# Deferring eight tables of a recommendation model's last half-step, with filler products on TensorE

## The chip, the cores and the metric

One Trainium2 chip, one core. The metric is the device time of one launch, in microseconds; shorter is better.

## The reference, cut to what matters

A batch of 2048 samples. Each has 13 dense features, which go through a bottom network of three layers to a vector of 64, and 26 table indices, each of which fetches a row of 64 numbers. The 27 vectors are multiplied with each other, and the 351 products and the dense vector go through a top network.

```python
x = jax.nn.relu(dense @ Wb0 + bb0)            # 13 -> 512
x = jax.nn.relu(x @ Wb1 + bb1)                # -> 256
d = jax.nn.relu(x @ Wb2 + bb2)                # -> 64
sp = emb[jnp.arange(NUM_TABLES)[None, :], sparse_idx]     # 26 tables of 12500 x 64
T = jnp.concatenate([sp, d[:, None, :]], axis=1)          # [2048, 27, 64]
Z = jnp.einsum('bnd,bmd->bnm', T, T)
li, lj = np.tril_indices(NUM_TABLES + 1, -1)
inter = Z[:, li, lj]                                      # 351 pairs
h = jnp.concatenate([d, inter], axis=1)
h = jax.nn.relu(h @ Wt0 + bt0)                # 415 -> 512
h = jax.nn.relu(h @ Wt1 + bt1)                # -> 256
p = jax.nn.sigmoid(h @ Wt2 + bt2)
```

## The kernel before

The batch is worked in 8 steps of 256 samples, each step in two halves of 128. GpSimd gathers the rows of 25 tables with indirect DMAs of 128 rows (50 in a step), and the rows of the 26th table are fetched one by one: 128 small DMAs in a step on SyncE's queue for one half and 128 on ScalarE's queue for the other. TensorE turns the gathered rows in runs of four tables (the seventh run has two), VectorE or ScalarE spreads them from PSUM into vecs_st, and TensorE then makes the products of each sample (the function gram). VectorE transposes the products in blocks, they are packed and turned once more, and the top network follows, for all steps but the last beside the turning of the next step's rows. In the last step the halves are gathered and multiplied one after the other (turn_last, gram_last), ScalarE takes a part of the spreading, and the top network of the second half stands at the very end. ScalarE executes in order, so its work of the last step comes behind its 1024 fetches.

Of the kernel before, what the change touches and what calls it, by code (L numbers as in the profile page):

```python
# [31 lines left out]
ACT = mybir.ActivationFunctionType  # L32
# [4 lines left out]
P = 128  # L37
# [3 lines left out]
DIM = 64  # L41
# [42 lines left out]

def top_row_order():
# [13 lines left out]
def build(nc, x, idx, fetch_idx, emb, wb0, bb0, wb1, bb1, wb2, bb2, wt0, wt1, bt1, wt2, bt2, out):  # L99
# [3 lines left out]
    with ExitStack() as ctx:  # L103
        def sb(name, shape, dt=F32):
            return ctx.enter_context(nc.sbuf_tensor(name, shape, dt))
# [11 lines left out]
        wt0_sb = sb("wt0_sb", [P, PAIR_TILES + 1, T0])  # L117
        wt1_sb = sb("wt1_sb", [P, T0 // P, T1])
# [10 lines left out]
        idx_raw = sb("idx_raw", [P, STEPS * STEP_COLS], I32)  # L129
        idx_neg = sb("idx_neg", [P, STEPS * STEP_COLS], I32)  # L130
        idx_base = sb("idx_base", [P, STEPS * STEP_COLS], I32)
        idx_row = sb("idx_row", [P, STEPS * STEP_COLS], I32)
# [17 lines left out]
        feat_t = sb("feat_t", [PAIR_ROWS, 2, PAIR_TILES, P])  # L150
        ht0_t = sb("ht0_t", [P, T0 // P, P])
# [24 lines left out]
        rows_landed_last = [[sem(f"rows_landed_last{h}_{r}") for r in range(NR)] for h in range(2)]  # L176
        rows_turned = sem("rows_turned")
# [55 lines left out]
        def turned_half(h, r):  # L233

            first, n = RUNS[r]
            part = slice(DIM * h, DIM * (h + 1))
            return (vecs_st[part, :, first:first + n].rearrange("p c t -> p t c"),
                    ps_turn[(h * NR + r) % 2][part, 0:n, :])
# [16 lines left out]

        block = ctx.enter_context(nc.Block())

        @block.sync
        def _(sp):
# [6 lines left out]
            sp.dma_start(wt0_sb[:, :, :], wt0.rearrange("k p n -> p k n")).then_inc(top_loaded, 16)  # L266
            sp.dma_start(wt1_sb[:, :, :], wt1.rearrange("(k p) n -> p k n", p=P)).then_inc(top_loaded, 16)
# [17 lines left out]
        def _(pool):  # L285
            nc.gpsimd.iota(idx_base[:, :], [[0, STEPS], [VOCAB, FETCHED], [0, 2]], base=0,
# [33 lines left out]
            for h in range(2):  # L320
                for staged, lo, hi in parts:
                    if h == 0:
                        begin(STEPS - 1, staged, hi)
                    for r in range(lo, hi):
                        first = RUNS[r][0]
                        for t in range(first, first + GATHERED[r]):
                            gather(t, h, rows_landed_last[h][r])

        @block.tensor
        def _(pe):  # L330
# [37 lines left out]
            def turn_last(h, r):  # L368

                first, n = RUNS[r]  # L370
                k = h * NR + r
# [8 lines left out]
                for j in range(n):  # L380
                    turned = nc.tensor.transpose(ps_turn[k % 2][0:cols, j, :], rows[:, first + j, 0:cols], ident[:, :])  # L381
                turned.then_inc(rows_turned, 1)
# [19 lines left out]

            def gram_last(h):
# [3 lines left out]
                pe.wait_ge(vecs_act, (NR * (h + 1) + 1) // 2)  # L407
                pe.wait_ge(vecs_dve, i * NR + NR * (h + 1) // 2)
                if h == 0:
                    pe.wait_ge(d_placed, STEPS)  # L410
                else:

                    pe.wait_ge(gram_turned, i * 4 + 2)
                part = slice(DIM * h, DIM * (h + 1))
                for u in range(2):
                    for g in range(HALF):
                        for v in range(4):
# [5 lines left out]
                summed.then_inc(gram_summed, 1)  # L423

# [8 lines left out]
            def top_0_d(i, u, m):  # L433
# [3 lines left out]
                if m == 0 and u == 1:  # L437
# [3 lines left out]
                                 d_t[:, u, :], start=True, stop=False)  # L441

            def top_0_pairs(i, u, m):

                for k in range(PAIR_TILES):
                    summed = nc.tensor.matmul(top_0_blocks(u, m // 2)[:, m % 2, :],  # L446
                                              wt0_sb[0:PAIR_ROWS, k, m * P:(m + 1) * P],
                                              feat_t[:, u, k, :], start=False, stop=(k == PAIR_TILES - 1))
                if m % 2 == 1:
                    summed.then_inc(t0_summed, 1)  # L450

            def top_0(i, u, blocks=range(T0 // P), begun=False):

                for m in blocks:
                    if m > 0 or not begun:
                        top_0_d(i, u, m)
# [96 lines left out]
            pe.wait_ge(top_loaded, 16 * 5)  # L553
# [5 lines left out]
        def _(act):  # L559
# [351 lines left out]
```

## Time and profile before

| what | value |
|---|---|
| time, median of 3 | 879.4 us (878.5 to 880.58) |
| the profiled execution: its own time | 887.19 us |
| the profiled execution: span | 885.2 us |
| busy: TensorE / weight loads | 303.7 / 219.9 us |
| busy: VectorE / ScalarE / GpSimd | 243.5 / 13.7 / 379.7 us |
| chain that ended last | ScalarE's queue 58%, issue 35%, TensorE 5% |
| mean granted TensorE clock | 0.627 |

Times in the rows are microseconds from the start of the span, with durations in microseconds unless marked ns. The chain is followed back from the last instruction, at each step to what released it. "Busy" is the time in which an engine executed; a clock of 1.00 is full speed, 2.4 GHz, and 0.50 is half of it.

### The profile page before, as it was taken

The numbers are of one execution on the slowest core, as the hardware profiler recorded it, in microseconds if no ns is written. First come the engines' busy times: TensorE is split into PE (matmuls) and PEld (weight loads), VectorE is DVE, ScalarE is ACT, GpSimd is POOL, SyncE is SP. The second block draws the span as 40 slices with busy tenths as digits, with TensorE's granted clock in tenths as the row PEclk, the third lists the DMA queues.
The fourth block names the chain that finished last, engine by engine and source line by source line (L and its number), as shares of the span: only waits on it lengthen the run. The fifth ranks groups of instructions, "written<-read, shape, count | busy, mean of one in ns | idle before, by whom it ended". The sixth has DMA issues, their size and how long they took to land.

```text
span 885.2 us, 12271 instructions
## 1 busy us (share of the span) xinstructions
PE 303.7 (34%) x3370; PEld 219.9 (25%) x3370; DVE 243.5 (28%) x375; ACT 13.7 (2%) x23; POOL 379.7 (43%) x406
## 2 busy tenths in 40 slices
PE   4637603181104500164012700137000821115676
PEld 1213201070004400163002600126000710004565
DVE  5114504073203701046021900228200732003121
ACT  0000000000000000000000000000000000000211
POOL 6770671606770273703772075431774052750000
PEclk9757955586555855558555955558555775557668
DMA  5430230202430031301331033110332021320000
GB/s 137 27 27 5 23 26 5 25 4 22 27 27 5 11 26 13 25 5 14 26 27 11 3 27 21 15 14 5 28 27 18 2 20 11 27 20 2 1 2 3
DMA packets 19969, 16.90 MB, mean 19 GB/s; under 512 B 11683, under 2 KB 12972, under 8 KB 19897
## 3 DMA queue, kind: packets, MB, share of 16 engines
q0 software_dynamic: 12800, 13.13, 19.0%
q1 hardware_dynamic: 4378, 2.68, 1.1%
q10 hardware_dynamic: 2732, 0.51, 0.3%
q14 instruction: 47, 0.39, 0.2%
q8 instruction: 12, 0.20, 0.1%
HBM read 16.28 MB, written 0.01 MB: 18 GB/s over the span
## 4 chain that ended last, share of the span: by engine, by line
ACTq 58%; issue 35%; PE 5%; DVE 1%; ACT 1%; DMA 0%; DVEq 0%
ACTq L634 51%; ACTq L242 8%; PE ps_t L477 1%; PE ps_t L446 1%; PE ps_turn L381 1%; PE ps_gram L419 1%; PE ps_feat L446 0%; DMA idx_raw<-in_idx 0%; ACT vecs_st L569 0%; PE ps_t L467 0%; DVE gram_s L712 0%; PE ps_feat L429 0%; PE ps_t L440 0%; ACTq L627 0%; ACT feat L583 0%
## 5 line engine op out<-in xcount | busy, mean ns | idle before, releaser
L307 POOL DMA_INDIRECT rows<-in_emb,idx_step x400 | 378.0, 945 | 409.3 <-PE ps_turn L365 219.8
L397 PE MATMUL ps_gram<-vecs_mv,vecs_st 128*32 128x54 f32 x1792 | 69.9, 292 | 238.6 <-issue 209.0
L397 PEld LDWEIGHTS ps_gram<-vecs_mv,vecs_st 128*32 128x32 f32 x1792 | 53.4, 168 | 256.6 <-issue 223.6
L365 PE MATMUL ps_turn<-ident,rows 128*128 128x128 f32 x182 | 30.5, 306 | 228.2 <-DVE rows L696 158.9
L702 DVE COPY vecs_mv<-ps_turn 64x512 f32<-64x512 f32 (+1 forms) x98 | 96.6, 986 | 0.7
L712 DVE STREAM_TRANSPOSE gram_s<-ps_gram 128x864 f32<-128x864 f32 x16 | 17.3, 1083 | 278.4 <-PE ps_gram L397 266.7
L365 PEld LDWEIGHTS ps_turn<-ident,rows 128*128 128x128 f32 x182 | 22.5, 155 | 236.9 <-issue 229.1
L696 DVE COPY rows<-fetched 128x128 f32<-128x128 f32 x8 | 1.8, 227 | 196.1 <-DMA fetched<-in_emb 122.8
L702 DVE COPY vecs_st<-ps_turn 128x512 f32<-128x512 f32 (+1 forms) x49 | 47.3, 965 | 5.2 <-PE ps_turn L365 4.5
L343 PE MATMUL ps_t<-hb,wb_sb 128*128 128x512 f32 x64 | 33.8, 690 | 21.0 <-issue 21.0
L446 PE MATMUL ps_t<-feat_t,wt_sb 117*128 117x128 f32 x192 | 35.2, 334 | 0.6 <-ACT feat_t L587 0.6
L477 PE MATMUL ps_t<-wt_sb,ht_t 128*128 128x256 f32 x128 | 33.5, 407 | 0.0
L446 PEld LDWEIGHTS ps_t<-feat_t,wt_sb 117*128 117x128 f32 x192 | 32.4, 249 | 0.9 <-ACT feat_t L587 0.9
L446 PE MATMUL ps_feat<-feat_t,wt_sb 117*128 117x128 f32 x192 | 27.3, 279 | 0.0
L351 PE MATMUL ps_turn<-hb,wb_sb 128*64 128x512 f32 x16 | 13.0, 957 | 40.7 <-DVE hb L666 36.6
L477 PEld LDWEIGHTS ps_t<-wt_sb,ht_t 128*128 128x128 f32 x128 | 24.1, 198 | 7.8 <-issue 5.0
L446 PEld LDWEIGHTS ps_feat<-feat_t,wt_sb 117*128 117x128 f32 x192 | 25.1, 199 | 0.0
L343 PEld LDWEIGHTS ps_t<-hb,wb_sb 128*128 128x128 f32 x64 | 14.0, 225 | 40.9 <-issue 40.9
L666 DVE TENSOR_SCALAR hb<-ps_t,bb_sb 128x512 f32<-128x512 f32 x8 | 5.8, 748 | 55.1 <-remote 38.1
L569 ACT ACTIVATE vecs_st<-ps_turn 64x512 f32<-64x512 f32 (+1 forms) x7 | 6.8, 969 | 829.3 <-issue 819.0
L429 PE MATMUL ps_feat<-ident,feat 128*117 128x128 f32 x48 | 12.8, 391 | 17.0 <-DVE feat L720 14.4
L381 PE MATMUL ps_turn<-ident,rows 128*64 128x128 f32 (+1 forms) x52 | 10.5, 343 | 15.2 <-ACT vecs_st L569 14.9
(57 smaller groups left out, 228.9 us busy)
## 6 DMA issues: line engine op xcount, KB each, us to landing
fetched<-in_emb SPq DMA_DIRECT2D x1024, 0.2 KB
fetched<-in_emb ACTq DMA_DIRECT2D x1024, 0.2 KB
rows<-in_emb,idx_step POOLq DMA_INDIRECT x400
wt_sb<-in_wt SPq DMA_DIRECT2D x1, 1024.0 KB
wb_sb<-in_wb SPq DMA_DIRECT2D x1, 512.0 KB
wt_sb<-in_wt SPq DMA_DIRECT2D x1, 512.0 KB
idx_raw<-in_idx SPq DMA_DIRECT2D x1, 175.0 KB, 3.1
wt_sb<-in_wt ACTq DMA_DIRECT2D x1, 128.0 KB
```

The lines of the kernel that those rows point to most:

```text
L242: _, places = nc.values_load_multi_w_load_instructions(fetch_at[h * PARTS + q:h * PARTS + q + 1, bass.ds(i * PART, PART)], engines=(engine ...
L307: nc.gpsimd.indirect_dma_start(rows[:, t, h * DIM:(h + 1) * DIM], None, emb_rows, bass.IndirectOffsetOnAxis(idx_step[:, c:c + 1], 0)).then ...
L343: summed = nc.tensor.matmul((ps_t0, ps_t1)[m][:, :], wb1_sb[:, k, m * P:(m + 1) * P], hb0[:, k, :], start=(k == 0), stop=(k == B0 // P - 1))
L351: summed = nc.tensor.matmul(ps_b2, wb2_sb[:, k, :], hb1[:, k, :], start=(k == 0), stop=(k == B1 // P - 1))
L365: turned = nc.tensor.transpose(ps_turn[r % 2][:, j, :], rows[:, first + j, :], ident[:, :])
L381: turned = nc.tensor.transpose(ps_turn[k % 2][0:cols, j, :], rows[:, first + j, 0:cols], ident[:, :])
L397: summed = nc.tensor.matmul(ps_gram[32 * v:32 * v + 32, b, g * 2 * VECS:(g + 1) * 2 * VECS], vecs_st[:, c, :], vecs_mv[:, c, :, :].rearran ...
L446: summed = nc.tensor.matmul(top_0_blocks(u, m // 2)[:, m % 2, :], wt0_sb[0:PAIR_ROWS, k, m * P:(m + 1) * P], feat_t[:, u, k, :], start=Fal ...
L477: summed = nc.tensor.matmul(ps_t1[:, 0:T1], ht0_t[:, k, :], wt1_sb[:, k, :], start=False, stop=(k == T0 // P - 1))
L634: act.dma_start(landing(side, 1, q * PART + j), emb_bytes[bass.ds(places[j], ROW_BYTES)])\
L702: moved = nc.vector.tensor_copy(to, source)
L712: nc.vector.transpose(gram_s[u][:, 0:VECS * SLOTS], unit_products(VECS)).then_inc(gram_turned, 1)
```

## The change

Tables 16 to 23 of the last step's second half (the late tables) are taken out of the ordinary runs and gathered last. Their gathers are tiles of another form: one indirect DMA brings 4 tables x 32 samples (8 such tiles, so the number of gathers stays 25 for this half), and the samples are taken in four quarters. The second half's products first run over vecs_st with zeros in the places of the late tables. Then the late tiles are turned and spread, and per quarter 32 products of 32 x 8 are made for the late tables alone (gram_late). These are transposed on VectorE, turned on TensorE, moved out of PSUM by ScalarE and VectorE, and multiplied with a second copy of the weight rows (wt0_late), added in PSUM to the top network's first layer, of which the part without the late tables has run by then. A function stay_busy puts products whose output nobody reads (128 x 128 by 128 x 256) at three places within the second half's products and three places' worth behind them. The second weight tensor (2 x 128 x 512 numbers) is loaded at the start on SyncE's queue, ahead of its fetches.

```diff
--- before.py
+++ after.py
@@ -82,6 +82,18 @@
 HALF = 16
 
 
+LATE = 4 * HEAD
+LATE_N = 8
+LATE_TILES = LATE_N // 4
+QUARTERS = 4
+LATE_RUNS = [(q, 0, LATE_TILES) for q in range(QUARTERS - 1)] + [(QUARTERS - 1, k, 1) for k in range(LATE_TILES)]
+
+
+LAST_RUNS = [(0, r) for r in range(NR)] + [(1, NR - 1)] + [(1, r) for r in range(HEAD)]
+LAST_NR = len(LAST_RUNS)
+IDX_COLS = STEPS * STEP_COLS + QUARTERS * LATE_TILES
...
+def late_row_order():
+
+    order = np.full((LATE_TILES, P), DIM + DELTAS * VECS + 1, np.int64)
+    for k in range(LATE_TILES):
+        for jj in range(4):
+            j = LATE + 4 * k + jj
+            for i in range(VECS):
+                if i < j or i >= LATE + LATE_N:
+                    hi, lo = max(i, j), min(i, j)
+                    order[k, 32 * jj + i] = DIM + hi * (hi - 1) // 2 + lo
+    return order
+
+
...
 
-        def turned_half(h, r):
-
+        def turned_half(k):
+
+            h, r = LAST_RUNS[k]
             first, n = RUNS[r]
             part = slice(DIM * h, DIM * (h + 1))
-            return (vecs_st[part, :, first:first + n].rearrange("p c t -> p t c"),
-                    ps_turn[(h * NR + r) % 2][part, 0:n, :])
+            return vecs_st[part, :, first:first + n].rearrange("p c t -> p t c"), ps_turn[k % 2][part, 0:n, :]
+
+        late_blocks = [ps_feat[0][:, 0, :], ps_turn[1][:, 0, :]]
+
+        def late_rows(q, k):
+
+            return rows[:, LATE + LATE_TILES * q + k, :]
+
+        def turned_late(l):
+
+            q, tile, n = LATE_RUNS[l]
+            u, g = q // 2, 8 * (q % 2)
+            to = vecs_st[DIM:2 * DIM, :, LATE + 4 * tile:LATE + 4 * (tile + n)]
+            to = to.rearrange("p (u v g) (n t) -> p n u g t v", u=2, v=4, t=4)
+            return [(to[:, j, u, g:g + 8].rearrange("p g t v -> p t v g"),
+                     ps_turn[(LAST_NR + l) % 2][DIM:2 * DIM, j, :].rearrange("p (t v g) -> p t v g", t=4, v=4))
+                    for j in range(n)]
 
...
 
...
             sp.dma_start(wt1_sb[:, :, :], wt1.rearrange("(k p) n -> p k n", p=P)).then_inc(top_loaded, 16)
...
@@ -317,14 +372,23 @@
                             for h in range(2):
                                 gather(t, h, rows_landed[r])
 
-            for h in range(2):
-                for staged, lo, hi in parts:
-                    if h == 0:
-                        begin(STEPS - 1, staged, hi)
-                    for r in range(lo, hi):
-                        first = RUNS[r][0]
-                        for t in range(first, first + GATHERED[r]):
-                            gather(t, h, rows_landed_last[h][r])
+            for staged, lo, hi in parts:
+                begin(STEPS - 1, staged, hi)
+                for r in range(lo, hi):
+                    first = RUNS[r][0]
+                    for t in range(first, first + GATHERED[r]):
+                        gather(t, 0, rows_landed_last[0][r])
+            for h, r in LAST_RUNS[NR:]:
+                first = RUNS[r][0]
+                for t in range(first, first + GATHERED[r]):
+                    gather(t, h, rows_landed_last[h][r])
+
+            pool.wait_ge(idx_done, 6)
+            for l, (q, tile, n) in enumerate(LATE_RUNS):
+                for k in range(tile, tile + n):
+                    c = STEPS * STEP_COLS + k * QUARTERS + q
+                    nc.gpsimd.indirect_dma_start(late_rows(q, k)[:, DIM:], None, emb_rows,
+                                                 bass.IndirectOffsetOnAxis(idx_row[:, c:c + 1], 0)).then_inc(late_landed[l], 16)
 
         @block.tensor
         def _(pe):
...
@@ -365,10 +429,10 @@
                     turned = nc.tensor.transpose(ps_turn[r % 2][:, j, :], rows[:, first + j, :], ident[:, :])
                 turned.then_inc(rows_turned, 1)
 
-            def turn_last(h, r):
-
+            def turn_last(k):
+
+                h, r = LAST_RUNS[k]
                 first, n = RUNS[r]
-                k = h * NR + r
                 pe.wait_ge(rows_landed_last[h][r], 16 * GATHERED[r])
                 if r == NR - 1:
                     pe.wait_ge(fetched_moved, STEPS + 2)
@@ -381,6 +445,19 @@
                     turned = nc.tensor.transpose(ps_turn[k % 2][0:cols, j, :], rows[:, first + j, 0:cols], ident[:, :])
                 turned.then_inc(rows_turned, 1)
 
+            def turn_late(l):
+
+                q, tile, n = LATE_RUNS[l]
+                k = LAST_NR + l
+                pe.wait_ge(late_landed[l], 16 * n)
+                if k % 2 == 0:
+                    pe.wait_ge(vecs_act, k // 2)
+                else:
+                    pe.wait_ge(vecs_dve, (STEPS - 1) * NR + k // 2)
+                for j in range(n):
+                    turned = nc.tensor.transpose(ps_turn[k % 2][:, j, :], late_rows(q, tile + j), ident[:, :])
+                turned.then_inc(rows_turned, 1)
+
             def gram(i, u):
...
 
+            def stay_busy(n):
+
+                for _ in range(n):
+                    nc.tensor.matmul(spare, wt1_sb[:, 0, 0:P], wt1_sb[:, 0, :], start=True, stop=True)
+
             def gram_last(h):
 
                 i = STEPS - 1
 
-                pe.wait_ge(vecs_act, (NR * (h + 1) + 1) // 2)
-                pe.wait_ge(vecs_dve, i * NR + NR * (h + 1) // 2)
+                done = (NR, LAST_NR)[h]
+                pe.wait_ge(vecs_act, (done + 1) // 2)
+                pe.wait_ge(vecs_dve, i * NR + done // 2)
                 if h == 0:
                     pe.wait_ge(d_placed, STEPS)
                 else:
+                    pe.wait_ge(late_cleared, 1)
 
                     pe.wait_ge(gram_turned, i * 4 + 2)
                 part = slice(DIM * h, DIM * (h + 1))
                 for u in range(2):
                     for g in range(HALF):
+                        if h == 1 and (u, g) != (0, 0) and g % (HALF // 2) == 0:
+                            stay_busy(1)
                         for v in range(4):
                             c = 64 * u + 16 * v + g
...
                                 start=True, stop=True, tile_position=(DIM * h, 32 * v))
                 summed.then_inc(gram_summed, 1)
 
+            def gram_late(q):
+
+                if q == 0:
+                    pe.wait_ge(gram_turned, STEPS * 4)
+
+                done = LAST_NR + (q + 1 if q < QUARTERS - 1 else len(LATE_RUNS))
+                pe.wait_ge(vecs_act, (done + 1) // 2)
+                pe.wait_ge(vecs_dve, (STEPS - 1) * NR + done // 2)
+                part = slice(DIM, 2 * DIM)
+                u = q // 2
+                for g in range(8 * (q % 2), 8 * (q % 2) + 8):
+                    for v in range(4):
+                        c = 64 * u + 16 * v + g
+                        summed = nc.tensor.matmul(
+                            ps_gram[32 * v:32 * v + 32, u, g * LATE_N:(g + 1) * LATE_N],
+                            vecs_st[part, c, :], vecs_st[part, c, LATE:LATE + LATE_N],
+                            start=True, stop=True, tile_position=(DIM, 32 * v))
+                summed.then_inc(late_summed, 1)
+
+            def turn_late_feat():
+
+                pe.wait_ge(late_stood, 1)
+                for k in range(LATE_TILES):
+                    turned = nc.tensor.transpose(late_blocks[k], late_s[:, k, :], ident[:, :])
+                turned.then_inc(late_turned, 1)
+
+            def top_0_late(m):
+
+                if m == 0:
+                    pe.wait_ge(late_low, 1)
+                for k in range(LATE_TILES):
+                    if m == 0 and k == 1:
+                        pe.wait_ge(late_high, 1)
+                    summed = nc.tensor.matmul(top_0_blocks(1, m // 2)[:, m % 2, :],
+                                              wt0_late_sb[:, k, m * P:(m + 1) * P],
+                                              late_t[:, k, :], start=False, stop=(m % 2 == 1 and k == LATE_TILES - 1))
+                if m % 2 == 1:
+                    summed.then_inc(t0_summed, 1)
+
             def turn_feat(i, u):
...
@@ -438,22 +563,21 @@
 
                     pe.wait_ge(t0_low, i * 2 + 1)
                 nc.tensor.matmul(top_0_blocks(u, m // 2)[:, m % 2, :], wt0_sb[0:D_ROWS, PAIR_TILES, m * P:(m + 1) * P],
-                                 d_t[:, u, :], start=True, stop=False)
-
-            def top_0_pairs(i, u, m):
+                                 d_t[:, u, :], start=(not shared or m % 2 == 0), stop=False)
+
+            def top_0_pairs(i, u, m, closed=True):
 
                 for k in range(PAIR_TILES):
                     summed = nc.tensor.matmul(top_0_blocks(u, m // 2)[:, m % 2, :],
                                               wt0_sb[0:PAIR_ROWS, k, m * P:(m + 1) * P],
-                                              feat_t[:, u, k, :], start=False, stop=(k == PAIR_TILES - 1))
-                if m % 2 == 1:
+                                              feat_t[:, u, k, :], start=False, stop=(closed and k == PAIR_TILES - 1))
+                if closed and m % 2 == 1:
                     summed.then_inc(t0_summed, 1)
 
-            def top_0(i, u, blocks=range(T0 // P), begun=False):
+            def top_0(i, u, blocks=range(T0 // P)):
 
                 for m in blocks:
-                    if m > 0 or not begun:
-                        top_0_d(i, u, m)
+                    top_0_d(i, u, m)
                     if m == 0:
 
                         pe.wait_ge(feat_moved, i * 2 + u + 1)
@@ -522,26 +646,45 @@
 
             def last_step():
                 i = STEPS - 1
-                land(i, lambda r: turn_last(0, r))
+                land(i, turn_last)
                 gram_last(0)
-                turn_last(1, 0)
+                turn_last(7)
+                turn_last(8)
                 turn_feat(i, 0)
-                for r in range(1, NR - 3):
-                    turn_last(1, r)
-
                 top_0(i, 0, blocks=range(0, 2))
-                turn_last(1, NR - 3)
+                turn_last(9)
                 top_0(i, 0, blocks=range(2, 4))
                 top_1_bias(i, 0)
-                turn_last(1, NR - 2)
+                turn_last(10)
                 top_1_sum(i, 0)
-                turn_last(1, NR - 1)
+                top_0_d(i, 1, 0, shared=True)
+                top_0_d(i, 1, 1, shared=True)
+                turn_last(11)
                 gram_last(1)
-
-                top_0_d(i, 1, 0)
+                turn_late(0)
+                turn_late(1)
+                stay_busy(2)
+                gram_late(0)
+                gram_late(1)
+                turn_feat(i, 1)
+                turn_late(2)
+                stay_busy(1)
+
+                pe.wait_ge(feat_moved, STEPS * 2)
+                top_0_pairs(i, 1, 0, closed=False)
+                top_0_pairs(i, 1, 1, closed=False)
+                turn_late(3)
+                gram_late(2)
+                turn_late(4)
+                top_0_d(i, 1, 2, shared=True)
+                top_0_pairs(i, 1, 2, closed=False)
+                gram_late(3)
+                top_0_d(i, 1, 3, shared=True)
+                top_0_pairs(i, 1, 3, closed=False)
                 top_1_bias(i, 1)
-                turn_feat(i, 1)
-                top_0(i, 1, begun=True)
+                turn_late_feat()
+                for m in range(T0 // P):
+                    top_0_late(m)
                 top_1_sum(i, 1)
 
...
@@ -564,9 +707,19 @@
                                                   d_all[:, bass.ds((STEPS - 1) * STEP + h * P, P)], ACT.Copy)
                 placed.then_inc(d_placed, 1)
 
-            def spread_last(h, r):
-                act.wait_ge(rows_turned, (STEPS + h) * NR + r + 1)
-                nc.scalar.activation(*turned_half(h, r), ACT.Copy).then_inc(vecs_act, 1)
+            def spread_last(k):
+                act.wait_ge(rows_turned, STEPS * NR + k + 1)
+                nc.scalar.activation(*turned_half(k), ACT.Copy).then_inc(vecs_act, 1)
+
+            def spread_late(l):
+                act.wait_ge(rows_turned, STEPS * NR + LAST_NR + l + 1)
+                for to, source in turned_late(l):
+                    moved = nc.scalar.activation(to, source, ACT.Copy)
+                moved.then_inc(vecs_act, 1)
+
+            def move_late():
+                act.wait_ge(late_turned, 1)
+                nc.scalar.activation(late_t[:, 0, :], late_blocks[0], ACT.Copy).then_inc(late_low, 1)
 
             def copy_d_last():
...
@@ -594,22 +747,25 @@
 
             def last_step():
                 i = STEPS - 1
-                spread_last(0, 0)
+                spread_last(0)
                 place_d_last()
                 relu_top(i - 1, 0)
-                spread_last(0, 2)
+                spread_last(2)
                 relu_top(i - 1, 1)
-                spread_last(0, 4)
+                spread_last(4)
                 copy_d_last()
-                spread_last(0, 6)
+                spread_last(6)
                 pack(i, 0)
                 move_feat(i, 0)
-                spread_last(1, 1)
-                spread_last(1, 3)
+                spread_last(8)
                 relu_top(i, 0)
-                spread_last(1, 5)
+                spread_last(10)
+                spread_late(0)
                 pack(i, 1)
                 move_feat(i, 1)
+                spread_late(2)
+                spread_late(4)
+                move_late()
                 relu_top(i, 1)
 
...
-            def spread_last(h, r):
-                dve.wait_ge(rows_turned, (STEPS + h) * NR + r + 1)
-                nc.vector.tensor_copy(*turned_half(h, r)).then_inc(vecs_dve, 1)
+            def spread_last(k):
+                dve.wait_ge(rows_turned, STEPS * NR + k + 1)
+                nc.vector.tensor_copy(*turned_half(k)).then_inc(vecs_dve, 1)
+
+            def clear_late():
+
+                dve.wait_ge(gram_summed, (STEPS - 1) * 2)
+                nc.vector.memset(vecs_st[DIM:2 * DIM, :, LATE:LATE + LATE_N], 0.0).then_inc(late_cleared, 1)
+
+            def spread_late(l):
+                dve.wait_ge(rows_turned, STEPS * NR + LAST_NR + l + 1)
+                for to, source in turned_late(l):
+                    moved = nc.vector.tensor_copy(to, source)
+                moved.then_inc(vecs_dve, 1)
+
+            def stand_late():
+
+                dve.wait_ge(late_summed, QUARTERS)
+                products = ps_gram[:, :, 0:HALF * LATE_N].rearrange("p b (c v) -> p v b c", v=LATE_N)
+                nc.vector.transpose(late_s[:, :, :].rearrange("p k c -> p (k c)"), products).then_inc(late_stood, 1)
+
+            def move_late():
+                dve.wait_ge(late_turned, 1)
+                nc.vector.tensor_copy(late_t[:, 1, :], late_blocks[1]).then_inc(late_high, 1)
 
             def turn_gram(i, u):
...
@@ -792,28 +969,38 @@
 
             def last_step():
                 i = STEPS - 1
-                spread_last(0, 1)
+                spread_last(1)
                 relu_high(i - 1, 0)
                 logit(i - 1, 0)
-                spread_last(0, 3)
+                clear_late()
+                spread_last(3)
                 relu_high(i - 1, 1)
                 logit(i - 1, 1)
                 move_fetched(i, i % 2, STEPS // 2)
-                spread_last(0, 5)
+                spread_last(5)
                 turn_gram(i, 0)
-                spread_last(1, 0)
-                spread_last(1, 2)
-                spread_last(1, 4)
+                spread_last(7)
+                spread_last(9)
                 relu_high(i, 0)
-                spread_last(1, 6)
                 logit(i, 0)
+                spread_last(11)
                 turn_gram(i, 1)
+                spread_late(1)
+                spread_late(3)
+                stand_late()
+                move_late()
                 relu_high(i, 1)
                 logit(i, 1)
 
             nc.vector.memset(ones[:, :], 1.0).then_inc(filled, 1)
 
-            for n, (lo, hi) in enumerate(((0, STEP_COLS), (STEP_COLS, STEPS * STEP_COLS))):
+            for jj in range(4):
+                for k in range(LATE_TILES):
...
 
         "x": by_step(get("r_dense"), (5, 3, 2, 4, 0, 1), (5, 3, 4, 1, 0, 2)).reshape(DENSE, BATCH),
...
         "wt1": get("L0_rec_Wt1"),
```

## Rows read from the trace of the kernel before

**Rows 1.** Timeline, GpSimd's last gathers, then fetches and the first spread of the last step:
```profile
787.45 0.94 POOL L307 DMA_INDIRECT rows<-in_emb,idx_step  x1 [0.30 <-issue]
788.70 0.94 POOL L307 DMA_INDIRECT rows<-in_emb,idx_step  x1 [0.30 <-issue]
...
824.87 1.02 ACT L569 ACTIVATE vecs_st<-ps_turn 64x512 f32<-64x512 f32 x1 [818.95 <-issue]
```

**Rows 2.** Timeline, TensorE from the second half's last turns to the end of its products:
```profile
862.44 0.66 PE L381 MATMUL ps_turn<-ident,rows 128*128 128x128 f32 x4
...
865.78 1.64 PE L419 MATMUL ps_gram<-vecs_st 64*32 64x27 f32 x172 [0.73 <-issue]
```

**Rows 3.** Timeline, TensorE behind those products:
```profile
872.79 0.99 PE L429 MATMUL ps_feat<-ident,feat 128*117 128x128 f32 x3 [1.13 <-ACT feat L583]
...
874.36 1.65 PE L446 MATMUL ps_t<-feat_t,wt_sb 117*128 117x128 f32 x6 [0.58 <-ACT feat_t L587]
...
878.68 0.83 PE L446 MATMUL ps_feat<-feat_t,wt_sb 117*128 117x128 f32 x6
...
879.35 1.89 PE L477 MATMUL ps_t<-wt_sb,ht_t 128*128 128x256 f32 x8
```

More of the change, by code:

```diff
@@ L96, in top_row_order, with build @@
     return order
-def build(nc, x, idx, fetch_idx, emb, wb0, bb0, wb1, bb1, wb2, bb2, wt0, wt1, bt1, wt2, bt2, out):
+def late_row_order():
[8 more added lines that the diff above has]
+    return order
+def build(nc, x, idx, fetch_idx, emb, wb0, bb0, wb1, bb1, wb2, bb2, wt0, wt0_late, wt1, bt1, wt2, bt2, out):
     emb_rows = emb.rearrange("t v d -> (t v) d")
@@ L117, in build @@
         wt0_sb = sb("wt0_sb", [P, PAIR_TILES + 1, T0])
+        wt0_late_sb = sb("wt0_late_sb", [P, LATE_TILES, T0])
         wt1_sb = sb("wt1_sb", [P, T0 // P, T1])
@@ L127, in build @@
         ones = sb("ones", [P, P])
[L129 to L132, printed above, removed]
+        idx_raw = sb("idx_raw", [P, IDX_COLS], I32)
+        idx_neg = sb("idx_neg", [P, IDX_COLS], I32)
+        idx_base = sb("idx_base", [P, IDX_COLS], I32)
+        idx_row = sb("idx_row", [P, IDX_COLS], I32)
         idx_step = sb("idx_step", [P, STEP_COLS], I32)
@@ L150, in build @@
         feat_t = sb("feat_t", [PAIR_ROWS, 2, PAIR_TILES, P])
+        late_s = sb("late_s", [P, LATE_TILES, P])
+        late_t = sb("late_t", [P, LATE_TILES, P])
         ht0_t = sb("ht0_t", [P, T0 // P, P])
@@ L176, in build @@
         rows_landed_last = [[sem(f"rows_landed_last{h}_{r}") for r in range(NR)] for h in range(2)]
+        late_landed = [sem(f"late_landed{n}") for n in range(len(LATE_RUNS))]
+        late_base_ready = sem("late_base_ready")
+        late_cleared = sem("late_cleared")
+        late_summed = sem("late_summed")
+        late_stood = sem("late_stood")
+        late_turned = sem("late_turned")
+        late_low = sem("late_low")
+        late_high = sem("late_high")
         rows_turned = sem("rows_turned")
@@ L254, in unrolled_pairs @@
                     bass.AP(gram_s[u], SLOTS, [[WRAP * SLOTS, P], [SLOTS, DELTAS], [SLOTS + 1, VECS]]))
+        spare = ps_t1[:, T1:2 * T1]
         block = ctx.enter_context(nc.Block())
@@ L266, in _ @@
             sp.dma_start(wt0_sb[:, :, :], wt0.rearrange("k p n -> p k n")).then_inc(top_loaded, 16)
+            sp.dma_start(wt0_late_sb[:, :, :], wt0_late.rearrange("k p n -> p k n")).then_inc(top_loaded, 16)
             sp.dma_start(wt1_sb[:, :, :], wt1.rearrange("(k p) n -> p k n", p=P)).then_inc(top_loaded, 16)
@@ L285, in _ @@
         def _(pool):
-            nc.gpsimd.iota(idx_base[:, :], [[0, STEPS], [VOCAB, FETCHED], [0, 2]], base=0,
+            nc.gpsimd.iota(idx_base[:, 0:STEPS * STEP_COLS], [[0, STEPS], [VOCAB, FETCHED], [0, 2]], base=0,
                            channel_multiplier=0).then_inc(base_ready, 1)
@@ L431, in turn_feat, with top_0_d @@
                 turned.then_inc(feat_turned, 1)
-            def top_0_d(i, u, m):
+            def top_0_d(i, u, m, shared=False):
                 if m == 0 and u == 0:
@@ L552, in _ @@
             first_step()
-            pe.wait_ge(top_loaded, 16 * 5)
+            pe.wait_ge(top_loaded, 16 * 6)
             with pe.Fori(1, STEPS - 1) as i:
@@ L639, in _ @@
             last_step()
-            act.wait_ge(top_loaded, 16 * 5)
+            act.wait_ge(top_loaded, 16 * 6)
             act.wait_ge(logit_ready, 2 * STEPS)
@@ L814, in _ @@
             nc.vector.memset(ones[:, :], 1.0).then_inc(filled, 1)
-            for n, (lo, hi) in enumerate(((0, STEP_COLS), (STEP_COLS, STEPS * STEP_COLS))):
+            for jj in range(4):
+                for k in range(LATE_TILES):
+                    c = STEPS * STEP_COLS + k * QUARTERS
+                    nc.vector.memset(idx_base[32 * jj:32 * (jj + 1), c:c + QUARTERS], (LATE + 4 * k + jj) * VOCAB)\
+                        .then_inc(late_base_ready, 1)
+            for n, (lo, hi) in enumerate(((0, STEP_COLS), (STEP_COLS, IDX_COLS))):
                 raw, neg = idx_raw[:, lo:hi], idx_neg[:, lo:hi]
@@ L823, in _ @@
                 dve.wait_ge(idx_done, n * 3 + 2)
+                if n == 1:
+                    dve.wait_ge(late_base_ready, 4 * LATE_TILES)
                 if n == 0:
@@ L851, in _ @@
                 bottom_12(c)
-            dve.wait_ge(top_loaded, 16 * 5)
+            dve.wait_ge(top_loaded, 16 * 6)
             dve.wait_ge(pads_ready, 3)
@@ L881 @@
     idx = by_step(get("r_sparse_idx"), (4, 0, 1, 3, 5, 2), (1, 0, 2, 3, 5, 4)).reshape(P, STEPS, TABLES, 2)
+    late_idx = idx[:, STEPS - 1, LATE:LATE + LATE_N, 1].reshape(2, 4, 2, 8, LATE_TILES, 4)
+    late_idx = late_idx.transpose(5, 1, 3, 4, 0, 2).reshape(P, QUARTERS * LATE_TILES)
     arrays = {
         "x": by_step(get("r_dense"), (5, 3, 2, 4, 0, 1), (5, 3, 4, 1, 0, 2)).reshape(DENSE, BATCH),
-        "idx": np.ascontiguousarray(idx[:, :, 0:FETCHED, :]).reshape(P, STEPS * STEP_COLS),
+        "idx": np.concatenate([np.ascontiguousarray(idx[:, :, 0:FETCHED, :]).reshape(P, STEPS * STEP_COLS), late_idx], 1),
         "fetch_idx": np.ascontiguousarray(idx[:, :, FETCHED, :].reshape(PARTS, PART, STEPS, 2).transpose(3, 0, 2, 1))
@@ L898 @@
         "wt0": wt0_rows[top_row_order()],
+        "wt0_late": wt0_rows[late_row_order()],
         "wt1": get("L0_rec_Wt1"),
```

## The prediction

> The reordering aims at gathers that land last, but in this trace they do not. GpSimd has issued its last gather at 789.6 us, while ScalarE, busy with its own fetches, makes the first spread of the last step only at 824.87 us [rows 1]. From there on the end is set by TensorE's in-order work and the handovers behind the products, so deferring eight tables removes no wait for data: 0 us.
>
> What counts is the work on that path. Ahead of the products eight turns go away, about 1.5 us by 0.66 us for four [rows 2], two dense products come in (0.4), the last spread doubles in size (about 0.4), and three unread products stand among the others: one is two records, a quarter of the 1.89 us that eight took [rows 3], so 1.4 us. That makes +0.7 us. Behind the products come eight turns (1.3), 128 late products in 256 records (2.4, by 172 records in 1.64 us [rows 2]), two turns and their copies (1.0), eight late weight products in 16 records (2.2, by 0.83 us for six [rows 3]) and three more unread ones (1.4): 8.3 us. About 4 us of that disappears in the waits for VectorE's transposes, for pack and for move (1.13 and 0.58 us are shown as idle, the rest is now filled with a dense and a bias product). If the filling holds the clock at full speed, the turns and first weight products, 0.99 and 1.65 us at half clock against 0.83 us for six at full clock [rows 3], give back about 1.8 us. Sum: +0.7 + 8.3 - 4 - 1.8 = +3.2 us, so 882.6 us.
>
> The strongest way to the other side: without the profiler's records the waits are wider than they look, the late work fits wholly into them and the clock stays up through the whole tail, which would give about 877 us.
>
> I predict 882.6 us, with a range of 879.4 to 886.0; faster by over 0.2% 0.12, within 0.2% 0.25, slower by over 0.2% 0.63.

## The result, and the profile after

| | kernel before | changed kernel |
|---|---|---|
| median of 42 runs each | 879.56 us | 887.33 us |
| ratio to the kernel before | | 1.0093, 95% interval 1.0073 to 1.0112: about 8.2 us more (6.4 to 9.9); the medians differ by 7.8 us |
| the profiled execution: its own time | 887.19 us | 880.85 us |
| the profiled execution: span | 885.2 us | 879.1 us |

The change makes the kernel 0.9% slower. The two profiled executions stand the other way round: single executions of one kernel lie up to 15 us apart (one of the kernel before, at 1066 us, left aside), the one that was profiled of the changed kernel is faster than all its timed ones, and the one of the kernel before is among its slowest. So the spans are not compared here, only stretches within them, and the timed runs decide. Every ratio here is taken from the fast executions alone and is not the quotient of the medians.

What the changed kernel's timeline shows for GpSimd's last gather and ScalarE's first spread of the last step, the counterpart of [rows 1] (start, duration, engine, line, operation, and in brackets the idle time before it and what ended it):

```profile
790.37 0.95 POOL L390 DMA_INDIRECT rows<-in_emb,idx_row  x1 [0.30 <-issue]
...
814.30 1.02 ACT L712 ACTIVATE vecs_st<-ps_turn 64x512 f32<-64x512 f32 x1 [808.41 <-issue]
...
865.48 0.33 PE L458 MATMUL ps_turn<-ident,rows 128*128 128x128 f32 x1
```

The last late tile's gather has run by 791.3 us; it is turned 74 us later, at 865.48 us. Nothing waits for the last gathers here.

The same timeline on TensorE, the counterpart of [rows 2]: the products of the second half with the unread products (L483) between them.

```profile
853.17 0.74 PE L505 MATMUL ps_gram<-vecs_st 64*32 64x27 f32 x64 [1.15 <-issue]
853.84 0.70 PE L483 MATMUL ps_t<-wt_sb 128*128 128x256 f32 x2
...
858.15 0.75 PE L505 MATMUL ps_gram<-vecs_st 64*32 64x27 f32 x64
```

And behind them, the counterpart of [rows 3]. L524 are the late products, L554 the turn of the packed pairs, L571 the weight products of the ordinary pairs, L534 the turns of the late products, L544 the late weight products, L601 the last layer but one.

```profile
860.59 1.50 PE L524 MATMUL ps_gram<-vecs_st 64*32 64x8 f32 x128 [0.23 <-DVE gram_s L891]
...
862.02 0.58 PE L554 MATMUL ps_feat<-ident,feat 128*117 128x128 f32 x3
...
863.18 1.60 PE L571 MATMUL ps_t<-feat_t,wt_sb 117*128 117x128 f32 x12
...
867.41 0.45 DVE L880 STREAM_TRANSPOSE late_s<-ps_gram 128x256 f32<-128x256 f32 x1 [2.08 <-PE ps_gram L524]
...
868.62 0.69 PE L591 MATMUL ps_t<-bt_sb,ones 1*128 1x256 f32 x2
869.25 0.14 PEld L534 LDWEIGHTS ps_feat<-ident,late_s 128*128 128x128 f32 x1 [0.33 <-issue]
...
869.72 0.28 ACT L722 ACTIVATE late_t<-ps_feat 128x128 f32<-128x128 f32 x1 [3.50 <-PE ps_turn L534]
...
870.05 1.96 PE L544 MATMUL ps_t<-late_t,wt_late_sb 128*128 128x128 f32 x8 [0.37 <-ACT late_t L722]
...
871.80 1.91 PE L544 MATMUL ps_feat<-late_t,wt_late_sb 128*128 128x128 f32 x8
...
873.30 1.76 PEld L601 LDWEIGHTS ps_t<-wt_sb,ht_t 128*128 128x128 f32 x8
873.51 1.96 PE L601 MATMUL ps_t<-wt_sb,ht_t 128*128 128x256 f32 x8
...
876.35 0.39 SPq L336 DMA_DIRECT2D out<-probs  x1
```

From 869.25 us, the first turn of the late products, to 873.30 us, where L601's weight loads begin, TensorE does nothing but the late tables' last link: 4.05 us in which all else has been done. VectorE's transpose of the late products (L880) isn't part of it in this execution: it ended at 867.86 us, while TensorE was busy with L571. The turn of the packed pairs and the first twelve ordinary weight products took 0.58 and 1.60 us, where the kernel before had 0.99 us for the turn and 1.65 us for the first six: the full clock did shorten them. The windows view of the changed kernel gives the clock for it (columns: stretch, its length, busy time and count of TensorE, weight loads, VectorE, ScalarE, GpSimd, then the granted clock, the DMA share and GB/s):

```profile
865.00:870.00 5.00, 4.58 (x149) 3.64 (x139) 1.06 (x3) 0.66 (x2) 0.00 (x0) 1.00 0.03 7
870.00:873.30 3.30, 3.25 (x16) 3.25 (x16) 0.02 (x1) 0.39 (x2) 0.00 (x0) 0.53 0.00 0
```

The clock was at its upper level, 2.4 GHz, up to 870 us and fell to 1.2 GHz just for the late weight products (0.94 from 873.3 to 876.0 us).

The last step, cut at the same places in the timelines of all kernels that ran (us; "first spread" is the start of ScalarE's first of the last step, "the store" the issue of the store of the result, "the end" that of the span):

| kernel | first spread | to the first half's products | these | to the second half's products | these | behind them, to the store | behind them, to the end | first spread to end |
|---|---|---|---|---|---|---|---|---|
| before | 824.87 | 16.5 | 7.2 | 17.2 | 4.5 | 11.9 | 14.95 | 60.3 |
| changed | 814.30 | 18.7 | 5.0 | 15.2 | 5.7 | 17.5 | 20.2 | 64.8 |
| changed, late weights loaded last | 820.83 | 17.0 | 4.7 | 15.1 | 5.6 | 18.1 | 20.9 | 63.2 |
| changed, no unread products | 819.00 | 16.8 | 6.2 | 15.9 | 5.0 | 22.7 | 25.5 | 69.4 |
| changed, last link left out | 825.48 | 17.0 | 7.2 | 15.5 | 5.4 | 13.5 | 15.4 | 60.4 |
| changed, all late work left out | 821.54 | 16.2 | 5.3 | 16.0 | 5.3 | 12.6 | 14.4 | 57.2 |
| before, with the load alone | 821.94 | 16.5 | 6.9 | 17.3 | 4.4 | 12.0 | 13.8 | 59.0 |
| before, with the unread products alone | 823.05 | 16.1 | 4.7 | 14.9 | 5.4 | 13.8 | 15.6 | 56.8 |

From the changed kernel's timeline against the one before: between the halves' products 2.0 us less (17.2 to 15.2), within the second half's 1.3 us more (4.5 to 5.7), and behind them 5.6 us more up to the issue of the store (11.9 to 17.5). The column up to the store is the one to compare. From the issue of the store (in the kernel before at the row below) to the end of the span the first four kernels of the table have 2.7 to 3.1 us, the other four 1.8 to 1.9 us, and no edit touches that part.

```profile
882.13 0.39 SPq L281 DMA_DIRECT2D out<-probs  x1
```

The 2.0 us between the halves are not shown to come from the change: the kernel before with the unread products alone has the same code there and took 14.9 us. The 18.7 us in one column are a wait for SyncE's last fetches that this one execution had and the others had not. The first half's products, whose code is the same in all, differ by 2.5 us between these executions.

### The profile page after: what moved, and what is told of

Read it like the earlier page. It is cut to its first block, busy times and chain, and to the rows that moved or that the text cites. A ratio compares the mean times of both kernels' runs of the same rounds, so it can differ in the third digit from the quotient of the medians.

```text
span 879.1 us, 12871 instructions
## 1 busy us (share of the span) xinstructions
PE 311.8 (35%) x3656; PEld 228.7 (26%) x3656; DVE 245.6 (28%) x388; ACT 14.6 (2%) x28; POOL 379.7 (43%) x406
## 4 chain that ended last, share of the span: by engine, by line
ACTq 58%; issue 35%; PE 5%; ACT 1%; DVE 0%; DVEq 0%
ACTq L790 51%; ACTq L294 7%; PE ps_t L601 1%; PE ps_gram L505 1%; PE ps_t L571 1%; PE ps_turn L445 1%; PE ps_feat L571 0%; PE ps_t L591 0%; PE ps_gram L524 0%; PE ps_t L483 0%; DVE gram_s L889 0%; PE ps_t L544 0%; PE ps_feat L565 0%; PE ps_feat L544 0%; ACT vecs_st L712 0%
## 5 line engine op out<-in xcount | busy, mean ns | idle before, releaser
L362 POOL DMA_INDIRECT rows<-in_emb,idx_step x392 | 370.5, 945 | 408.5 <-PE ps_turn L429 218.0
L474 PE MATMUL ps_gram<-vecs_mv,vecs_st 128*32 128x54 f32 x1792 | 71.7, 293 | 231.8 <-issue 202.2
L889 DVE STREAM_TRANSPOSE gram_s<-ps_gram 128x864 f32<-128x864 f32 x16 | 17.3, 1083 | 272.8 <-PE ps_gram L474 261.7
L571 PE MATMUL ps_t<-feat_t,wt_sb 117*128 117x128 f32 x192 | 35.0, 333 | 0.2 <-ACT feat_t L740 0.2
L601 PE MATMUL ps_t<-wt_sb,ht_t 128*128 128x256 f32 x128 | 33.6, 407 | 0.0
L571 PEld LDWEIGHTS ps_t<-feat_t,wt_sb 117*128 117x128 f32 x192 | 32.3, 248 | 0.8 <-ACT feat_t L740 0.8
L571 PE MATMUL ps_feat<-feat_t,wt_sb 117*128 117x128 f32 x192 | 27.3, 279 | 0.0
L415 PE MATMUL ps_turn<-hb,wb_sb 128*64 128x512 f32 x16 | 11.2, 836 | 45.0 <-DVE hb L822 32.8
L601 PEld LDWEIGHTS ps_t<-wt_sb,ht_t 128*128 128x128 f32 x128 | 24.3, 200 | 7.8 <-issue 5.0
L571 PEld LDWEIGHTS ps_feat<-feat_t,wt_sb 117*128 117x128 f32 x192 | 25.0, 198 | 0.2 <-issue 0.2
L554 PE MATMUL ps_feat<-ident,feat 128*117 128x128 f32 x48 | 13.3, 402 | 15.3 <-DVE feat L897 14.2
L415 PEld LDWEIGHTS ps_turn<-hb,wb_sb 128*64 128x64 f32 x16 | 2.4, 177 | 51.8 <-DVE hb L822 33.6
```

The source lines that it names most:

```text
L362: nc.gpsimd.indirect_dma_start(rows[:, t, h * DIM:(h + 1) * DIM], None, emb_rows, bass.IndirectOffsetOnAxis(idx_step[:, c:c + 1], 0)).then ...
L415: summed = nc.tensor.matmul(ps_b2, wb2_sb[:, k, :], hb1[:, k, :], start=(k == 0), stop=(k == B1 // P - 1))
L474: summed = nc.tensor.matmul(ps_gram[32 * v:32 * v + 32, b, g * 2 * VECS:(g + 1) * 2 * VECS], vecs_st[:, c, :], vecs_mv[:, c, :, :].rearran ...
L554: turned = nc.tensor.transpose(ps_feat[u][0:PAIR_ROWS, k, :], feat[:, u, k * PAIR_ROWS:(k + 1) * PAIR_ROWS], ident[:, :])
L601: summed = nc.tensor.matmul(ps_t1[:, 0:T1], ht0_t[:, k, :], wt1_sb[:, k, :], start=False, stop=(k == T0 // P - 1))
L889: nc.vector.transpose(gram_s[u][:, 0:VECS * SLOTS], unit_products(VECS)).then_inc(gram_turned, 1)
```

## The experiments

Each ran 12 times and was timed against the kernel before on the same chip. The median of that one was 881.09 us beside the last link left out and the unread products alone, and 879.34 us beside the other four. The changed kernel was not timed again beside them. So a difference from it, or between two variants, is one of two ratios, and the interval given with it is an estimate from their two intervals.

**The late weights loaded behind the fetches.**

```diff
-            sp.dma_start(wt0_late_sb[:, :, :], wt0_late.rearrange("k p n -> p k n")).then_inc(top_loaded, 16)
...
+            sp.dma_start(wt0_late_sb[:, :, :], wt0_late.rearrange("k p n -> p k n")).then_inc(late_loaded, 16)
+
             sp.wait_ge(probs_ready, 1)
```

> The changed kernel, except that the second weight tensor is loaded on SyncE's queue behind its 1024 fetches instead of ahead of them. Theory A (the cost lies in the work added behind the last products): no difference to the changed kernel, a ratio to the kernel before of about 1.009, +8 us. Theory B (the traces show only 4.8 us more between ScalarE's first spread of the last step and the end, the rest of the measured 7.8 us comes from the start, where the load delays SyncE's first fetch from 8.73 to 9.48 us and adds 0.5 MB): the ratio falls to about 1.005, +4.8 us.

Measured: 883.59 us, ratio 1.0056 (1.0028 to 1.0084). By itself this looks like Theory B, but its interval reaches that of the changed kernel, 1.0073 to 1.0112 (the difference is 3.3 us, 0.3 to 6.3), and the next run speaks against B.

**The load alone, in the kernel before.**

```diff
+            sp.dma_start(wt0_late_sb[:, :, :], wt0_late.rearrange("k p n -> p k n")).then_inc(top_loaded, 16)
             sp.dma_start(wt1_sb[:, :, :], wt1.rearrange("(k p) n -> p k n", p=P)).then_inc(top_loaded, 16)
```

> The kernel before with nothing added but an unread load of 2 x 128 x 512 numbers on SyncE's queue at the place of the second weight tensor. Theory A (cost behind the last products): ratio 1.000. Theory B (cost at the start): ratio about 1.003 to 1.004, +3 us.

Measured: 877.54 us, ratio 0.9982 (0.9949 to 1.0014), although SyncE's first fetch was issued still later than in the changed kernel. The timeline of SyncE's queue in this kernel:

```profile
9.87 815.86 SPq L279 DMA_DIRECT2D fetched<-in_emb  x1024
```

A later start by 1.1 us is lost among the 816 us that the 1024 fetches take. At most 0.14% can come from the load alone. Theory B of a cost of 3 us at the start falls. Nor do the traces show that the load delays the fetches: without late work and without unread products, both with the load ahead, SyncE's first fetch was issued at 8.80 and 8.52 us, against 8.73 us in the kernel before.

**No work on the late tables behind the products.** The last lines of TensorE's last step become:

```diff
                 gram_last(1)
-                turn_late(0)
-                turn_late(1)
-                stay_busy(2)
-                gram_late(0)
-                gram_late(1)
+                top_1_bias(i, 1)
                 turn_feat(i, 1)
-                turn_late(2)
-                stay_busy(1)
...
-                turn_late_feat()
-                for m in range(T0 // P):
-                    top_0_late(m)
                 top_1_sum(i, 1)
```

The spreads, the transpose and the copies of the late tables go too, on ScalarE and VectorE.

> The changed kernel, with the gathers in its new order and form, the load and the three unread products within the products kept, but without all that handles the late tables behind them: no turns, spreads, late products, transpose, late weight products or unread products there, so the late tables' part of the result is left out. Theory A: the cost is gone, a ratio of about 0.999 to 1.001 (the trace shows the way from the first half's products to the end of the second half's 0.8 us shorter than before). Theory B: about 3 us stay, a ratio of 1.003 to 1.004. A third cause, the form of the gathers or the order of the queues, would show here too.

Measured: 877.05 us, ratio 0.9982 (0.9954 to 1.0010). The whole cost is gone, 9.8 us (6.8 to 12.8) by the difference of the two ratios, although the gathers in the new order and form, the load and the three unread products within the products are all still there. This settles where the cost lies: behind the products. The edit takes the three unread products there away too; against the changed kernel without any unread products (1.0064, further down) the difference is still 7.2 us (3.4 to 11.0), so it is the work on the late tables. The trace has 12.6 us from the end of the products to the store instead of 17.5, only 4.9 us less. In this execution the clock was at half through most of the ordinary weight products:

```profile
868.42 2.93 PE L571 MATMUL ps_t<-feat_t,wt_sb 117*128 117x128 f32 x12 [0.58 <-ACT feat_t L724]
```

**The last link left out.** The late tables are turned, spread and multiplied, but nothing is done with the products:

```diff
-                turn_late_feat()
-                for m in range(T0 // P):
-                    top_0_late(m)
...
-                stand_late()
-                move_late()
```

> The changed kernel, except that nothing is done with the late products once they are made: no transpose of them, no turns, no copies, no late weight products, so the late tables' part of the result is left out. Late turns, spreads, the 128 late products and all six unread products stay. Theory A1 (the serial link at the very end sets the cost: in the trace of the changed kernel 869.25 to 873.30 us, 4.05 us in which everything waits for it): the time from the end of the second half's products to the end falls from 20.2 to about 16 us, ratio about 1.0045. Theory A2 (the turns, spreads and products per quarter set it): that time falls by at most 2 us and the ratio stays at 1.007 or more.

Measured: 885.11 us, ratio 1.0031 (0.9994 to 1.0068), 0.0062 or 5.5 us less than the changed kernel. The interval of that difference is 1.8 to 9.1 us. TensorE's timeline, the first weight products of the pairs and the end:

```profile
874.77 1.60 PE L571 MATMUL ps_t<-feat_t,wt_sb 117*128 117x128 f32 x12
...
879.76 0.83 PE L571 MATMUL ps_feat<-feat_t,wt_sb 117*128 117x128 f32 x6
880.52 0.69 PE L591 MATMUL ps_t<-bt_sb,ones 1*128 1x256 f32 x2
881.14 1.99 PE L601 MATMUL ps_t<-wt_sb,ht_t 128*128 128x256 f32 x8
```

L601 now begins where the turns of the late products had begun. From the end of the products to the store there are 13.5 us instead of 17.5 (3.9 us less), close to the 4.05 us of the link. Theory A1 holds: its ratio of 1.0045 lies within the interval, and the 1.007 of Theory A2 just outside. Against the kernel without any late work the trace has 1.0 us more (13.5 against 12.6), but that is not the price of the turns, spreads, 128 late products and unread products: the clock was at full speed here and at half there (1.60 against 2.93 us for the same twelve weight products, and 2.6 us over all four groups of them and the turn of the packed pairs). So in the traces they took about 3.6 us, an estimate, of which the clock gave 2.6 us back. The timed runs have 4.3 us (0.2 to 8.4) between these two kernels.

```profile
872.00:877.00 5.00, 4.75 (x212) 4.17 (x212) 1.19 (x4) 1.97 (x4) 0.00 (x0) 1.00 0.02 3
877.00:882.00 5.00, 4.59 (x102) 3.81 (x92) 0.42 (x1) 0.77 (x2) 0.00 (x0) 1.00 0.02 3
```

These rows of the windows view are from the kernel without the last link: the clock (third number from the right) stayed at 1.00 up to its last layers.

**No unread products.**

```diff
-                        if h == 1 and (u, g) != (0, 0) and g % (HALF // 2) == 0:
-                            stay_busy(1)
...
-                stay_busy(2)
...
-                stay_busy(1)
```

> The changed kernel without any of the unread products. Six of them take about 0.5 to 0.6 us each in the trace, 2.9 us in all (the four places behind and within the products that lie in the chain of waits show 0.63, 0.63, 0.63 and 0.43 us). If they only cost TensorE's time: 2.3 us less than the changed kernel, a ratio of about 1.006. If they keep the clock at full speed from 853 to 870 us, which then falls without them as it did in the kernel before at 870 us, the two cancel: a ratio of about 1.009; a ratio above 1.010 would mean that they pay.

Measured: 884.40 us, ratio 1.0064 (1.0031 to 1.0097). The profiled execution has 22.7 us from the end of the products to the store, 5.3 us more than with them, and the windows view of this kernel says why:

```profile
865.00:870.00 5.00, 4.85 (x126) 4.36 (x121) 0.22 (x1) 1.55 (x4) 0.00 (x0) 0.50 0.02 3
870.00:875.00 5.00, 5.00 (x125) 4.42 (x128) 0.39 (x1) 0.39 (x1) 0.00 (x0) 0.50 0.01 3
```

Half the clock in a stretch that had the full one with the unread products, though TensorE was busy for 9.85 of the 10 us. Yet the timed runs are not slower without them, but rather faster, by 2.6 us (from 5.9 faster to 0.8 slower). One profiled execution shows what a low clock costs; it doesn't show that most executions have it. The ratio above 1.010 that would have meant that they pay lies just outside the interval; whether they cost 2.3 us or cancel stays open.

**The unread products alone, in the kernel before.**

```diff
+                        if h == 1 and (u, g) != (0, 0) and g % (HALF // 2) == 0:
+                            stay_busy(1)
...
+                stay_busy(2)
+                turn_feat(i, 1)
+                stay_busy(1)
                 top_0_d(i, 1, 0)
                 top_1_bias(i, 1)
-                turn_feat(i, 1)
```

> The kernel before with nothing added but the six unread products, three within the second half's products, two behind them and one behind the turn of the packed pairs (written to a free part of another PSUM bank; the first dense product stands behind them). If they are only TensorE time: about 0.5 us each for the three within the products, the others in waits, so +1.5 to +2.5 us, ratio 1.002 to 1.003. If they hold the clock at full speed behind the products, where the kernel before ran at 0.58 and 0.67 from 870.1 to 879.3 us: the 14.95 us from the end of the products to the end of the run fall by 2 to 3 us, which cancels the cost or pays it back, ratio 0.998 to 1.000.

One more thing differs: the second half's first dense product and the bias product, which stood ahead of the turn of the packed pairs, now stand behind it.

Measured: 882.00 us, ratio 1.0002 (0.9956 to 1.0048): no effect that can be seen. The windows view of this kernel:

```profile
866.00:870.00 4.00, 3.29 (x15) 2.53 (x15) 0.00 (x0) 1.15 (x2) 0.00 (x0) 0.77 0.02 4
870.00:874.00 4.00, 4.00 (x20) 4.00 (x20) 0.00 (x0) 0.38 (x1) 0.00 (x0) 0.50 0.00 0
```

The turn of the packed pairs ran at the full clock (0.58 us instead of 0.99). Then the clock fell at about 868 us, ahead of the weight products, and stayed at half from 870 to 874 us although TensorE was busy for all 4.00 us; six weight products took 1.49 us again. From the end of the products to the store the trace has 13.8 us against 11.9 before: the filling moved the fall, but did not remove it.

## Why the forecast had the direction right and the size wrong

The forecast was 3.2 us slower, 882.6 us with a range of 879.4 to 886.0. The kernel took 887.33 us against 879.56 us for the kernel before, a ratio of 1.0093 (1.0073 to 1.0112), about 8.2 us slower: the right side, but above the range.

**Main cause.** The cost is the work on the late tables behind the second half's products. Its largest part that was singled out is the last link: two turns of the late products, two copies and 16 records of late weight products, all in series ahead of the last layers. With this link left out (and the transpose ahead of it), and everything else kept, the ratio to the kernel before was 1.0031 (0.9994 to 1.0068), 5.5 us (1.8 to 9.1) less than with it. From the end of the second half's products to the issue of the final store the trace had 13.5 instead of 17.5 us. With all late work behind the products left out, and the three unread products there, the ratio was 0.9982 (0.9954 to 1.0010), so nothing of the cost remained.

**The reordered gathers bring nothing: right.** The forecast read from the timeline that the gathers have all run 35 us before ScalarE, which is still issuing fetches, makes the first spread. In the changed kernel the last gather ends at 791.3 us and its tile is turned at 865.48 us, 74 us later. With the new gathers and none of the late work the kernel was as fast as before (0.9982, 0.9954 to 1.0010), so no gain or cost of their order and form shows.

**+0.7 us ahead of and within the second half's products: not refuted.** The kernel that keeps all of this and lacks only the work behind the products had a ratio of 0.9982 (0.9954 to 1.0010), from 4.0 us less to 0.9 us more. The traces can't decide it. Between the two halves' products the changed kernel took 15.2 us instead of 17.2, but the kernel before with nothing but unread products added, the same code in that stretch, took 14.9 us. Within the products the three unread ones took 0.6 us each, while an idle gap that no wait ends was 0.87 instead of 1.93 us, so that only 1.3 us were added (4.5 to 5.7 us). And the eight turns that go are 1.3 us by the forecast's own 0.66 us for four, not 1.5.

**8.3 us of added work behind the products, less 4 us hidden in waits and 1.8 us from the clock, so +2.5 us: this is the step that failed.** In timed runs the changed kernel lay 9.8 us (6.8 to 12.8) above the one without this work, so about the whole of the 8.3 us was paid there, and the 5.8 us taken off did not come. The traces show less, +5.6 us from the end of the products to the store (11.9 to 17.5), and show where the terms were off:

- The work was larger. Added up from its rows it is 10.25 us instead of 8.3: turns 1.64 (forecast 1.3), late products 2.93 (2.4), unread products 1.63 (1.4), last link 4.05 (forecast 3.2, of which 2.2 for the late weight products and 1.0 for turns and copies). The link grew because the clock fell to half just there (0.53 from 870.0 to 873.3 us): its 16 records took 3.25 us, 0.2 us each, instead of 0.14.
- Less of it was hidden, about 2.7 us instead of 4 (an estimate: 10.25 less 1.95 from the clock less the measured 5.6). What hides work is its place in the chain. Six turns, half of the late products and the unread ones stand where TensorE would otherwise wait for VectorE's transposes, the packing and the move, and there almost nothing was paid: from the end of the products to the first weight product it was 4.3 us (858.90 to 863.18) against 4.1 (870.25 to 874.36). What stood among the weight products added 1.1 us. The last link stands in no wait, since it is the last input of the layer that everything behind it needs.
- The clock gave about what was forecast for the products named, 1.95 us instead of 1.8, with 1.00 granted where the kernel before had 0.50: the turn of the packed pairs took 0.58 us instead of 0.99, and the first twelve weight products 1.60 us instead of 3.14. But the forecast had the clock up for the late weight products too, and about 1.0 us of the gain was lost there again.

**Whether the unread products hold the clock up: open.** With all six put alone into the kernel before, the time did not change (ratio 1.0002, 0.9956 to 1.0048), and the clock fell to 0.50 before the weight products and stayed there from 870 to 874 us with TensorE busy all the time. Taken out of the changed kernel, they left it at 1.0064 (1.0031 to 1.0097) against 1.0093: not slower in the timed runs, though its one profiled execution had half the clock and took 5.3 us more behind the products. With them and without the last link, the clock stayed at 1.00 from 872 to 882 us. The Trainium skill, "TensorE: Matmul & The Clock Gate", Part 1, holds that the throttled state is the default and that activity releases it. The traces do not agree where they were read here: without unread products TensorE was busy for 9.85 of the 10 us from 865 to 875 us and the granted clock was 0.50 throughout; the measurement decides.

**The way to the other side that the forecast named, late work behind the products that fits wholly into the waits with the clock up, about 877 us:** it did not come. Of the late work, what stood ahead of the first weight product nearly fitted into the waits (4.3 us against 4.1 in the traces); the last link did not.

**What stays open.** The traces have 4.5 us more from ScalarE's first spread to the end (64.8 against 60.3), the timed runs 8.2 us (6.4 to 9.9). Likewise taking out the work behind the products is worth 4.9 us in the traces and 9.8 us (6.8 to 12.8) in the timed runs; how much of this is the last link (5.5 us, 1.8 to 9.1) and how much the rest (4.3 us, 0.2 to 8.4) is only roughly known. The early load of the late weights was the suspect for the rest. Put alone into the kernel before, it cost nothing (0.9982, 0.9949 to 1.0014); moved behind the fetches in the changed kernel, it gave 1.0056 (1.0028 to 1.0084), which overlaps with 1.0073 to 1.0112. The two point to different sides, and the intervals allow a share of about 1 us. Since the first half's products alone, the same code in all these kernels, took between 4.7 and 7.2 us, single profiled executions cannot close a gap of 3 us.

## What to carry to other kernels

Before data are moved to the end of an order, look in the timeline whether they land last: here they had landed 35 us before the engine that handles them was free. Splitting a sum so that its late part can come last adds a link to the serial end of the kernel, and that link is paid in full; write it down from its first input to its last output. The rest of the added work is hidden only where the engine would otherwise wait, so go through it place by place instead of taking a share off the sum, and let timed runs confirm what is taken off. And a clock that filler work is to hold up should be credited with nothing until timed runs show it.

## What the runs showed of the hardware that was not expected

In the kernel before, ScalarE's queue issued its fetches at a slower pace while GpSimd gathered. The rows: fetches issued while gathers ran (first row, 747 to 790 us) and after the last (second row, 790 to 811 us); the numbers are count, shortest, median and longest duration in ns, and first and last start:

```profile
L634 ACTq DMA_DIRECT2D fetched<-in_emb x32: 4/228/710, 747.1 to 787.7; - x32
...
L634 ACTq DMA_DIRECT2D fetched<-in_emb x44: 13/224/709, 790.5 to 810.9; - x44
```

That is one fetch in 1.3 us beside the gathers and one in 0.5 us without them, with the loads of the fetch addresses in both. The gathers alone are not the whole of it: they ran from 747.5 us on, and 21 of the 32 fetches were issued before 760 us. ScalarE's fetches fill the chain of waits for 51% of the span, and its last spreads come behind them. The cause of the slower pace was not tried.

TensorE can be busy and stay at half its clock: 5.00 of 5.00 us at 0.50 from 870 to 875 us in the changed kernel without the unread products, and 4.00 of 4.00 us at 0.50 in the kernel before with them.
